# Twenty-one unread fetches in the step-list phase of a graph network kernel

### What does this kernel compute?

```python
def _rgcn_layer(x, W, self_w, b, src, dst, edge_type, num_nodes):
    xW = jnp.einsum('ni,rio->rno', x, W)
    msg = xW[edge_type, src]
    agg = jax.ops.segment_sum(msg, dst, num_segments=num_nodes)
    return agg + x @ self_w + b
...
h = _rgcn_layer(x, W1, self_w1, b1, src, dst, edge_type, N_NODES)
h = jax.nn.relu(h)
out = _rgcn_layer(h, W2, self_w2, b2, src, dst, edge_type, N_NODES)
...
x = _layernorm(x + gnn(x))
x = _layernorm(x + two_attention_layers(x))     # softmax over each node's incoming edges
```

### Which lines change?

Seventeen indirect gathers are put behind the six of the phase on GpSimd. Fourteen fetch rows of the input `x` for 128 down to 16 partitions; three read `x` with indices that all lie over the bound, with the bounds check on. VectorE makes the index tile of these three. SyncE, once the indices are there, reads four of them into registers and fetches one row of `x` for each. GpSimd waits for its seventeen and SyncE for its four before their blocks end. Nothing reads the fetched data.

```diff
+                PROBES = [128] * 2 + [127] * 2 + [126] * 2 + [124] * 2 + [122] * 2 + [64] * 2 + [16] * 2
+                probe = t("probe", [P, len(PROBES), D])
+                probe_far = t("probe_far", [P, 3, D])
+                probe_row = t("probe_row", [P, 4, D])
+                far_i = t("far_i", [P, KB], I32)
+                probed, row_probed = s("probed"), s("row_probed")
...
                 def _(sp):
                     sp.wait_ge(zeroed, 1)

+                    sp.wait_ge(picked, 1)
+                    for n in range(4):
+                        at_row = bass.ds(sp.value_load(row_i[n:n + 1, 0:1], min_val=0, max_val=ET), 1)
+                        sp.dma_start(probe_row[n:n + 1, n, :], x[at_row, :]).then_inc(row_probed, 16)
                     sp.wait_ge(nodes_ready, 1)
...
                     sp.wait_ge(tail_out, 32)
+                    sp.wait_ge(row_probed, 64)
                     sp.wait_ge(x_loaded, 32)
...
                             in_offset=bass.IndirectOffsetOnAxis(ap=row_i[:, b:b + 1], axis=0)).then_inc(got[b], 16)
+                    for n, width in enumerate(PROBES):
+                        nc.gpsimd.indirect_dma_start(
+                            out=probe[0:width, n, :], out_offset=None, in_=x,
+                            in_offset=bass.IndirectOffsetOnAxis(ap=row_i[0:width, n % KB:n % KB + 1], axis=0)
+                        ).then_inc(probed, 16)
+                    for n in range(3):
+                        nc.gpsimd.indirect_dma_start(
+                            out=probe_far[:, n, :], out_offset=None, in_=x,
+                            in_offset=bass.IndirectOffsetOnAxis(ap=far_i[:, n:n + 1], axis=0),
+                            bounds_check=N - 1, oob_is_err=False).then_inc(probed, 16)
+                    pool.wait_ge(probed, 16 * (len(PROBES) + 3))
...
                     v.tensor_copy(tile_i[:, :], tile_f[:, :])
+                    v.tensor_scalar(far_i[:, :], row_f[:, :], float(N + 5), None, ALU.add)
                     v.tensor_copy(row_i[:, :], row_f[:, :]).then_inc(picked, 1)
```

### What does the profiler show before the change?

How to read it: one execution, slowest core, us unless ns; L and a number is a source line. 1 busy time by engine, 2 the same in 40 slices (tenths; PEclk the granted TensorE clock), 3 DMA queues, 4 the chain that set the end, 5 groups by cost and what they waited for, 6 DMA issues and landing times. The chain is left out here.

```text
span 4896.0 us, 82515 instructions
## 1 busy us (share of the span) xinstructions
PE 4003.8 (82%) x13504; PEld 2348.8 (48%) x13505; DVE 2953.4 (60%) x6398; ACT 1519.8 (31%) x5086; POOL 3246.3 (66%) x3290
## 2 busy tenths in 40 slices
PE   2979989988889889958888888888588888888884
PEld 1533334334434333324665566556346556655662
DVE  4233333332233333333888888888739888888887
ACT  0100000001100000001666666566226666666661
POOL 0067777771277777760888888888218888888881
PEclk9965565568855565569999999999889999999997
DMA  3343333333333333332655555566136655656661
GB/s 104 129 131 104 105 104 105 104 104 104 130 104 105 104 105 104 104 82 101 174 169 169 168 169 170 167 168 169 39 120 170 168 169 169 169 169 170 169 170 35
DMA packets 245539, 645.14 MB, mean 132 GB/s; under 512 B 62520, under 2 KB 102742, under 8 KB 240374
## 3 DMA queue, kind: packets, MB, share of 16 engines
q0 software_dynamic: 176512, 542.42, 39.3%
q1 hardware_dynamic: 68982, 102.24, 6.1%
HBM read 576.99 MB, written 67.44 MB: 132 GB/s over the span
## 5 line engine op out<-in xcount | busy, mean ns | idle before, releaser
L793 POOL DMA_INDIRECT c_c_rows<-table,c_c_index x1376 | 1310.4, 952 | 803.2 <-DVE c_c_index L775 555.3
L852 PE MATMUL bank<-c_c_rows,c_c_onehot 128*128 128x256 f32 x2752 | 1521.1, 666 | 227.6 <-DMA c_c_rows<-table,c_c_index 150.8
L852 PEld LDWEIGHTS bank<-c_c_rows,c_c_onehot 128*128 128x128 f32 x2752 | 656.4, 294 | 1091.9 <-DMA c_c_rows<-table,c_c_index 563.3
L841 DVE TENSOR_TENSOR OWN<-OWN,bank 128x256 f32 x688 | 289.9, 421 | 1139.2 <-PE bank L852 1139.1
L793 POOL DMA_INDIRECT t1a_rows<-table,t1a_index x688 | 704.6, 1024 | 361.8 <-ACT t1a_index L775 193.7
L793 POOL DMA_INDIRECT t0a_rows<-table,t0a_index x688 | 706.4, 1027 | 303.4 <-ACT t0a_index L775 136.5
L1069 PE MATMUL bank<-t1a_weighted,t1a_onehot 128*128 128x288 f32 x1376 | 400.0, 414 | 14.5 <-DVE t1a_weighted L1007 13.1
L1069 PE MATMUL bank<-t0a_weighted,t0a_onehot 128*128 128x288 f32 x1376 | 400.6, 414 | 13.6 <-DVE t0a_weighted L1007 11.7
L1040 PE MATMUL bank<-OWN,t0a_turned_onehot 128*128 x1376 | 377.2, 397 | 30.9 <-issue 23.7
L1040 PE MATMUL bank<-OWN,t1a_turned_onehot 128*128 x1376 | 375.5, 396 | 31.4 <-issue 24.1
L693 PE MATMUL bank<-weights,c_d_xt 128*128 128x512 f32 (+1 forms) x800 | 319.7, 556 | 0.2 <-ACT c_d_xt L705 0.2
(11 more groups left out here) (280 smaller groups left out, 5558.1 us busy)
## 6 DMA issues: line engine op xcount, KB each, us to landing
table<-c_d_stage SPq DMA_DIRECT2D x40, 1024.0 KB
c_c_rows<-table,c_c_index POOLq DMA_INDIRECT x1376, 2.8
t0a_resets<-step_resets SPq DMA_DIRECT2D x344, 32.1 KB
t1a_resets<-step_resets SPq DMA_DIRECT2D x344, 32.1 KB
t0a_rows<-table,t0a_index POOLq DMA_INDIRECT x688, 3.6
t1a_rows<-table,t1a_index POOLq DMA_INDIRECT x688, 3.6
table<-t0d_stage SPq DMA_DIRECT2D x20, 512.0 KB
table<-t1d_stage SPq DMA_DIRECT2D x20, 512.0 KB
```

The lines of the kernel that those rows point to most:

```text
L793: nc.gpsimd.indirect_dma_start(out=rows[:, U.slot, u, 0:width], out_offset=None, in_=table, in_offset=bass.IndirectOffsetOnAxis(ap=index_n ...
L841: nc.vector.tensor_tensor(own, own, bank[(U.slot - 1) % 2][:, 0:D], ALU.add).then_inc(added, 1)
L852: last = nc.tensor.matmul(bank[U.slot % 2][:, 0:D], onehot[:, U.slot, u, :], rows[:, U.slot, u, :], start=(u == 0), stop=(u == STEPS - 1))
```

### How fast was the old version?

| | us |
|---|---|
| median of three runs | 4897.1 |
| lowest, highest | 4896.2, 4897.55 |
| the profiled execution's span | 4896.0 |
| VectorE busy | 2953.4 |
| GpSimd busy | 3246.3 |
| TensorE busy | 4003.8 |

### Faster or slower?

Change in run time: +0.26%.

| | before | after |
|---|---|---|
| median, us (seven runs each, side by side) | 4896.94 | 4909.61 |
| lowest to highest, us | 4892.77 to 4901.93 | 4904.96 to 4912.96 |
| ratio, 95% interval | | 1.0026 (1.0015 to 1.0037) |
| span of the profiled execution, us | 4896.0 | 4911.2 |
| first operation of the first dense phase, us | 98.47 | 108.16 |

The kernel became slower by 0.26%, 12.7 us by the medians. The profiled execution after is the longest of its seven (4912.96 us timed), so the lengths of stages are compared here, not the two spans. The phase of the change ends 9.7 us later, which is most of the difference. (The expectations further down give the start of the dense phase as 98.43 and 108.13 us: they count from ScalarE's first operation there, 0.04 and 0.03 us ahead of VectorE's.)

A forecast was written before the change was run, and what follows sets the result against it. The prediction took VectorE's chain, ending at 96.65 us, to bound the changed phase. It summed 4897.1 + 0.2 (index operation) + 1.7 (contention) = 4899 us, range 4896 to 4905.

The forecast's parts named there:

- a way to 4911 us: In SyncE's part of the phase: each fetch, register load included, holds SyncE 7 us, so its first store goes 12 us late.
- the new gathers don't hold up the six that VectorE needs: On GpSimd: the new gathers come behind the six, the last of which begins at 61.37 us, so those are not late.
- GpSimd would stay off the path: On GpSimd: seventeen gathers at 1.25 us are issued by about 84 us and landed by 87 or 88, leaving 9 us slack.
- SyncE's four fetches fit into its idle time: On SyncE between 54.65 and 70.91 us: four fetches of 4 us each fit into 16 us of idle time.
- contention would cost 1 to 2 us: At stores and reloads, 70 to 84 us: gathers at about 105 GB/s stretch 3.5 us of busy slices by a third to a half.
- waits for landing don't grow, the queues being empty,: At SyncE's stores and reloads: waits for landing, with the queues empty, should not grow.
- VectorE would lose only 0.2 us: On VectorE's chain in the phase: the extra index operation adds under 0.2 us.
- later stages do the same work: Behind the phase: later stages do the same work; the sum holds no term for them.

### Why was the prediction wrong?

It forecast 4899 us (4896 to 4905), with 0.88 on a difference within 0.2%. Measured were 4909.61 us, 0.26% over before. The main cause: the two gathers of 127 rows each sit on one of the 16 DMA engines, and the next store on the critical path, SyncE's store of the node list, which is spread over all 16, could not complete until those engines had come to their share of it. Its landing took 8.71 us after the issue where it had taken 2.76, and of the 16 semaphore increments that report it the last came 4.4 us behind the next to last. With those two gathers made 128 wide, the phase ended 0.3 us later than before and the next time at the same moment (98.78 and 98.45 us against 98.47), where the change ended it 9.7 us later. With these two and two of 128 as the only added operations left, it ended 6.15 us later; the rest of the 9.7 is for the most part the wait for that list's reload, which was then issued among the other gathers. The forecast also named a way to 4911 us, close to what was measured, but by a mechanism that did not occur; that the number is near is chance.

**That the new gathers don't hold up the six that VectorE needs** was right: the reader of the six began 0.28 us later.

**That GpSimd would stay off the path** was right, though it was slower than forecast. It was to issue all seventeen by 84 us at 1.25 us each; it ended at 89.9 us, 17 us before VectorE. The price per gather came from gathers of 128 rows, and it goes by the width. The two of each width took 0.94 and 0.95 us for 128, 0.99 and 1.30 for 126, 1.28 and 1.29 for 124, 1.66 twice for 122, 2.56 and 2.87 for 127. If a width is split evenly over the largest number of engines up to 16 that divides it, an engine gets 8, 9, 31, 61 and 127 rows, and the shortest time of each width follows that order. The 1.30 us do not: beside VectorE's operations single gathers of 128 took up to 1.35 us in the other runs.

The Trainium skill states this rule on the page "DMA: Bandwidth & Descriptors", section "Why a DMA increments its semaphore by 16 and not by 1": the number of engines is the largest up to 16 that divides the slowest dimension of both sides, and 127 partitions go to one. The trace agrees, with 94 late rows behind two such gathers, 48 being one engine's share of the store; and gathers of 112 and 120, which the rule puts on 16 and 15 engines, were issued mostly in 0.92 to 0.99 us and delayed the phase by 1.2 us.

**That SyncE's four fetches fit into its idle time** was right: their issues took 4.03 us of the 16 us. The way to a slower end that was named, SyncE held up by them, did not happen; SyncE's first store was late by 1.73 us, of which 1.45 came from VectorE and 0.28 from the gathered rows.

**That contention would cost 1 to 2 us** is the step that failed. It treated the gathers as 105 GB/s of load spread over all DMA engines, and stretched the busy time of stores and reloads by a third to a half. For evenly spread gathers that size is about right: fourteen gathers of 128, more bytes than the change has, delayed the phase by 2.5 us, and widths of 112 and 120 by 1.2. The widths in the diff were not read for how they divide. The total rate says nothing about one engine's backlog: in the kernel with only two 128s and two 127s, the last 4 us of the store's wait passed with the DMA engines 8.7% busy together.

**That waits for landing don't grow, the queues being empty,** was wrong with it, and by the forecast's own timing the queues were not empty: it had GpSimd issue until 84 us, over the whole of the stores and reloads. The store's landing grew from 2.76 to 8.71 us, and that of its reload, the copy shifted by one, from 3.52 to 10.20. The second growth is in part a result of the first, since the late reload was issued just behind the two gathers of 122 rows. Twelve of its 16 semaphore increments came by 85.7 us, the last four from 89.2 to 91.8, and four is the count of engines that two gathers on two engines each would hold up; this was not tested by itself. The reload's last row moved at 87.6 us, so some 4 us of its wait lie behind its own data, where it was 0.5 us before the change; what they went to is open. Without the 127s the reload took 4.4 us in one profile and 6.6 in the next, so gathers other than those of 127 rows stretch it too; with two 127s and two 128s alone it took 3.8. Of the 13 us of growth, 4.26 came back from VectorE's later wait for the tile numbers, which it no longer had; the same wait hid the longer reload where there were no 127s.

**That VectorE would lose only 0.2 us** was wrong by 1.5 us: its six operations on the gathered rows took 2.77 us beside the issue of a 127, and 1.26 to 1.29 us beside the issue of gathers of 128 or 112. It is one hold: an operation took 1.93 us and ended with GpSimd's issue of the first 127 (68.06 and 68.03 us), and with the two 127s and two 128s alone one took 1.97 us and ended the same way (67.59 and 67.56). The operations of 128x768 beside the second 127's issue kept their 0.55 to 0.96 us. So neither GpSimd's issuing as such nor every long issue holds VectorE up; why it was this operation is open.

**That later stages do the same work** is true and still not the whole: of the 12.7 us by the medians, about 3 lie behind the phase (5.5 by the two profiles). The kernel without the 127s shows such a cost with no delay of the phase at all (ratios 1.0014, from 1.0004 to 1.0023, and 1.0011, from 1.0002 to 1.0020), and the kernel before, run again, does not (0.9996). Four of five profiles with seventeen added gathers show the last attention stage 3 to 4 us longer. What carries over to it from the phase is open, and so is whether that comes from the gathers out of bounds or SyncE's fetches, which were not tried apart.

### What carries over to other kernels?

Before an indirect gather is called cheap, divide its partition count by the engines it can use: fourteen of 112 and 120 or of 128 delayed the phase by 1 to 2.5 us here, two of 127 with two of 128 by 6. A transfer that is spread over all engines is as late as the busiest of them, so look for the tail of a store behind its burst, not at the mean rate. A wait for a landing in a chain of store and reload is where such a tail is paid, and each can pay anew: here the store waited 6 us longer and the reload 6.7.

### What did the runs show of the hardware?

Four things had not been expected. Behind gathers of 127 rows, a 384 KB store ran its burst at over 300 GB/s and then waited about 4 us more for its last 94 rows of 512 bytes, of 768. The issue of such a gather takes GpSimd 2.56 to 2.87 us where one of 128 rows takes 0.95. Beside the first such issue, one VectorE operation of 128x128, with the next one behind it, was held until the issue ended (1.93 us in place of 0.28), while the other four and the larger ones beside the second issue kept their times. And a change that ends its phase at the same moment can still leave the kernel about 5 us longer, far behind the place where it acts.
